# Edge terms of layer 0 fetched by SyncE, and each layer's last superblock in two units

**Profiler page.** The page is one execution under the profiler, slowest core; times in us unless marked ns, Lnnn a source line. Parts: engine busy times, 40 slices in busy tenths (PEclk is TensorE's granted clock), DMA queues, the critical chain, the costliest instruction groups (busy, mean ns, idle before and its releaser), DMA issues.

```text
span 6486.8 us, 155930 instructions
## 1 busy us (share of the span) xinstructions
PE 4106.8 (63%) x20821; PEld 3482.8 (54%) x20822; DVE 3571.8 (55%) x13782; ACT 1925.6 (30%) x6111; POOL 4618.2 (71%) x4862
## 2 busy tenths in 40 slices
PE   7777777787775446655556656644666555566564
PEld 7777777776774334444444444433444444444443
DVE  4555555555565545555555555564555555555557
ACT  2344334434432222222222222222222222222223
POOL 6677777777777277777777777727777777777772
PEclk6577666668665655555555555565555555555555
DMA  6444444444432122222222222212222222222221
GB/s 212 121 137 139 149 134 134 138 134 140 143 121 83 44 80 81 88 88 81 81 82 81 80 87 81 81 44 80 81 81 88 87 81 81 82 81 80 87 80 56
DMA packets 298585, 633.34 MB, mean 98 GB/s; under 512 B 124323, under 2 KB 171997, under 8 KB 298061
## 3 DMA queue, kind: packets, MB, share of 16 engines
q0 software_dynamic: 159152, 318.99, 17.8%
q1 hardware_dynamic: 77605, 198.31, 8.8%
q10 hardware_dynamic: 61304, 111.49, 5.2%
HBM read 604.84 MB, written 23.53 MB: 97 GB/s over the span
## 4 chain that ended last, share of the span: by engine, by line
POOL 47%; issue 21%; PE 19%; DVE 7%; ACT 3%; DMA 2%; DVEq 1%; ACTq 1%; POOLq 0%; SPq 0%
POOL ring L482 47%; PE bank L687 9%; PE bank L568 5%; PE bank L577 3%; ACT ring L918 2%; PE bank L632 1%; DVE hot L1225 1%; DMA rdall<-rdrows 1%; DVE nodes L1220 1%; DVEq L1220 1%; DMA ring<-table,ixs 1%; DVE nodes L1005 1%; DVE stats L1013 0%; DVE hbuf L1058 0%; DVE ring L1194 0%
## 5 line engine op out<-in xcount | busy, mean ns | idle before, releaser
L482 POOL DMA_INDIRECT ring<-table,ixs x4798 | 4554.8, 949 | 1711.2 <-issue 1683.4
L687 PE MATMUL bank<-ring,hot 128*128 x9672 | 2588.8, 435 | 503.4 <-DVE hot L1225 240.4
L687 PEld LDWEIGHTS bank<-ring,hot 128*128 128x128 f32 x9672 | 2115.3, 307 | 734.5 <-issue 724.6
L1220 DVE TENSOR_TENSOR nodes<-nodes,bank 128x134 f32 x4836 | 1425.2, 295 | 1321.5 <-PE bank L687 931.8
L918 ACT ACTIVATE ring<-ring,wcol x4836 | 1452.3, 388 | 148.3 <-DVE ring L1194 140.6
L1225 DVE TENSOR_SCALAR hot<-iota_row,rdcol 128x128 f32<-128x128 f32 x4836 | 1384.2, 305 | 77.0 <-issue 40.3
L907 ACT ACTIVATE wrow<-diff 62x128 f32<-62x128 f32 x78 | 24.1, 309 | 3376.9 <-DVE diff L1182 3376.9
L632 PE MATMUL bank<-dsplit,hot_t 128*128 x4836 | 707.3, 183 | 354.4 <-issue 105.0
L632 PEld LDWEIGHTS bank<-dsplit,hot_t 128*128 128x128 bf16 x4836 | 534.3, 116 | 643.0 <-issue 563.6
L645 PE MATMUL bank<-ident,scol 128*62 128x128 f32 x78 | 30.7, 393 | 997.1 <-DVE scol L1144 997.1
L645 PEld LDWEIGHTS bank<-ident,scol 128*62 128x62 f32 x78 | 10.0, 129 | 1001.5 <-issue 1001.5
(11 more groups left out here) (198 smaller groups left out, 1486.4 us busy)
## 6 DMA issues: line engine op xcount, KB each, us to landing
rdall<-rdrows SPq DMA_DIRECT2D x158, 992.0 KB
ea<-in_edge_attr ACTq DMA_DIRECT2D x197, 512.0 KB
ring<-table SPq DMA_DIRECT2D x4864, 0.5 KB
ring<-table,ixs POOLq DMA_INDIRECT x4798
table<-hbuf SPq DMA_DIRECT2D x36, 256.0 KB, 2.3
strow<-struct SPq DMA_DIRECT2D x80, 77.5 KB
tirow<-tirows SPq DMA_DIRECT2D x54, 93.0 KB
tnat<-tcol ACTq DMA_DIRECT2D x195, 12.0 KB
```

The lines of the kernel that those rows point to most:

```text
L482: p.indirect_dma_start(ring[:, h * G + k, 0:ROW], None, table, bass.IndirectOffsetOnAxis(ixs[:, h, k:k + 1], 0))\
L687: t.matmul(visit_sum(u), hot[:, u % 8, :], ring[:, bass.ds(h * G + q * HG + u, 1), :], start=True, stop=True)\
L1220: v.tensor_tensor(own, own, visit_sum(u), ALU.add)\
```

**Starting point.**

- time, median of 3: 6484.12 us (6484.07 to 6490.69)
- profiled execution: its time, its span: 6488.84 us, 6486.8 us
- busy: GpSimd, TensorE, VectorE, ScalarE: 71%, 63%, 55%, 30%
- gathers of table rows (GpSimd, L482): 4798, 949 ns each, idle before them 1711.2 us, of it 1683.4 "issue"
- idle of VectorE before it stages an index list (L1080): 737.6 us, of it 727.1 until a gather landed
- TensorE's granted clock: 0.5 to 0.7 of full speed

**Task.**

```python
def layer(h_in, p):
    Wl, asl, adl, Wel, ael, bl, gl, bel = p
    h = h_in @ Wl
    a = (h @ asl)[src_f] + (h @ adl)[dst_f] + ea_f @ (Wel @ ael)
    a = jnp.where(a > 0, a, 0.2 * a)
    m = jax.ops.segment_max(a, dst_f, num_segments=n)
    ea = jnp.exp(a - m[dst_f])
    denom = jax.ops.segment_sum(ea, dst_f, num_segments=n)
    alpha = ea / denom[dst_f]
    out = jax.ops.segment_sum(h[src_f] * alpha[:, None], dst_f, num_segments=n) + bl
    mu = jnp.mean(out, axis=-1, keepdims=True)
    var = jnp.var(out, axis=-1, keepdims=True)
    out = (out - mu) * jax.lax.rsqrt(var + 1e-05) * gl + bel
    return (out, None)
...
h, _ = jax.lax.scan(layer, x, (W, att_src, att_dst, W_e, att_edge, bias, ln_gamma, ln_beta))
...
x = _layernorm(x + h, axis=-1)
```

**Change tried.** In layer 0, from the third superblock on, SyncE loads the superblock's chunk numbers (from a new DRAM array `vchunk`, written once in the setup) and fetches the 62 rows of edge terms by one DMA each, instead of one indirect gather by GpSimd. SyncE fetches table rows only in layers 1 and 2, so GpSimd gathers all 62 visits of layer 0's superblocks. The last superblock of each layer is handled as two units of 31 visits, each with a chain of its own; the second unit uses the other half of the double buffers for its masks, and has its own semaphore for gathers. The gather of the last, empty visit is dropped (1611 visits in 1612 places).

```diff
+                    def load_chunks(m_sb):
+                        sp.wait_ge(s["spix_loaded"], 16 * (m_sb - 2) + 1)
                         sp.sem_inc(s["sp_paused"], 1)
-                        sp.dma_start(spix[:, :], vsrc[bass.ds(m_sb * G + G - 1, 1), :]).then_inc(s["spix_loaded"], 16)
-
-                    def fetch_rows(g, order):
+                        sp.dma_start(spix, vchunk[0:1, bass.ds(m_sb * G, GW)]).then_inc(s["spix_loaded"], 16)
+
+                    def fetch_t(m_sb, h, stored):
+
+                        for b in range(2):
+                            sp.wait_ge(t_stored[b], 16 * stored[b])
+                            sp.sem_inc(s["sp_paused"], 1)
+                        sp.wait_ge(s["spix_loaded"], 16 * (m_sb - 2) + 17)
+                        sp.sem_inc(s["sp_paused"], 1)
+                        for r0 in range(0, G, 8):
+                            some = fetch[r0 % 16:r0 % 16 + 8]
+                            sp.load(some, rpix[0:1, 0, r0:r0 + 8])
+                            for r in range(r0, min(r0 + 8, G)):
+                                row = sp.snap(some[r - r0], min_val=0, max_val=NCH - 1)
+                                sp.dma_start(traw[r:r + 1, h, :], tnat[bass.ds(row, 1), :]).then_inc(t_gathered[h], 16)
+
+                    def load_sources(order, m_sb, h):
+                        sp.wait_ge(s["rpix_loaded"], 16 * order + 1)
+                        sp.sem_inc(s["sp_paused"], 1)
+                        sp.dma_start(rpix[:, h, :], vsrc[bass.ds(m_sb * G + G - 1, 1), :]).then_inc(s["rpix_loaded"], 16)
+
+                    def fetch_rows(g, order, h):
 
                         sp.wait_ge(s["slots_free"], 2 * g + 2)
                         sp.sem_inc(s["sp_paused"], 1)
-                        sp.wait_ge(s["spix_loaded"], 16 * order + 17)
+                        sp.wait_ge(s["rpix_loaded"], 16 * order + 17)
                         sp.sem_inc(s["sp_paused"], 1)
                         for r0 in range(0, P, 8):
                             some = fetch[r0 % 16:r0 % 16 + 8]
-                            sp.load(some, spix[0:1, r0:r0 + 8])
+                            sp.load(some, rpix[0:1, h, r0:r0 + 8])
                             for k in range(8):
                                 row = sp.snap(some[k], min_val=0, max_val=N - 1)
-                                sp.dma_start(ring[r0 + k:r0 + k + 1, G - 1, 0:ROW], table[bass.ds(row, 1), :])\
-                                    .then_inc(rows_fetched[k % 2], 16)
+                                sp.dma_start(ring[r0 + k:r0 + k + 1, h * G + G - 1, 0:ROW], table[bass.ds(row, 1), :])\
+                                    .then_inc(rows_fetched[h][k % 2], 16)
+
+                    def stored_for(m_sb):
+                        items = (m_sb + 1) * (EPS_ // 2)
+                        return [items + (EXTRA + 2) // 2, items + (EXTRA + 1) // 2]
...
+                    def load_tail(with_t):
+                        sp.dma_start(strow[0:HG, 0, :], struct[VT:NV, :]).then_inc(struct_loaded[0], 16)
+                        for f in range(2):
+                            sp.dma_start(flags[:, 0, f, 0:HG], perv[f:f + 1, VT:NV]).then_inc(struct_loaded[0], 16)
+                        if with_t:
+                            load_tail_ti()
+
+                    def load_tail_ti():
+                        sp.dma_start(tirow[0:HG, 0, :], tirows[VT:NV, :]).then_inc(ti_loaded[0], 16)
...
+                    with nc.allow_non_contiguous_dma("1664 numbers of chunks, once"):
+                        sp.dma_start(vchunk[0, :].rearrange("(b r) -> r b", r=P), cvb[:, :]).then_inc(z["chunks_stored"], 16)
...
                         m_sb = 2 * pr + h
                         if isinstance(l, int):
                             store_ti(m_sb, h)
-                        sp.wait_ge(s["struct_used"], l * NSB + m_sb + 1)
+                            load_chunks(m_sb + 2)
+                        sp.wait_ge(s["struct_used"], l * NU + m_sb + 1)
                         load_rows(m_sb + 2, h, not isinstance(l, int))
-                        if h == 0:
-                            load_sources(l * NP2 + pr, m_sb + 2)
+                        inner = not isinstance(l, int)
+                        order = (l - 1) * 1 * NP2 + 1 * (pr + 1) + h
+                        if inner and h < 1:
+                            load_sources(order, m_sb + 2, h)
                         for q in range(2):
                             next_rd(l, m_sb + 1, m_sb + 2, q)
-                        if h == 0:
-                            fetch_rows(l * NSB + m_sb + 2, l * NP2 + pr)
-
-                    with sp.Fori(0, NP2 - 1) as pr:
+                        if inner and h < 1:
+                            fetch_rows(l * NSB + m_sb + 2, order, h)
+
+                    with sp.Fori(0, EPAIRS) as pr:
                         for h in range(2):
                             superblock(0, pr, h)
-                    for h in range(2):
-                        store_ti(NSB - 2 + h, h)
-                        sp.wait_ge(s["struct_used"], NSB - 2 + h + 1)
-                        load_rows(h, h, False)
-                        if h == 0:
-                            for q in range(2):
-                                next_rd(0, NSB - 1, 0, q)
+                            fetch_t(2 * pr + h + 2, h, stored_for(2 * pr + h + 2))
+                    with sp.Fori(EPAIRS, NP2 - 1) as pr:
+                        for h in range(2):
+                            superblock(0, pr, h)
+                            fetch_t(2 * pr + h + 2, h, T_STORES)
+                    store_ti(NSB - 2, 0)
+                    sp.wait_ge(s["struct_used"], NSB - 1)
+                    load_tail(False)
+                    for q in range(2):
+                        next_rd(0, NSB - 1, 0, q)
+                    store_ti(NSB - 1, 1)
...
-                    def superblock(l, pr, h, fresh_wait, slots=None):
+                    def superblock(l, pr, h, last=False):
                         m_sb = 2 * pr + h
                         g = l * NSB + m_sb
+                        slots = G - (NV - NVIS) if last else G if isinstance(l, int) or h >= 1 else G - 1
                         pool.wait_ge(s["index_staged"], g + 1)
-                        for k in range(slots or G - 1 + h):
+                        for k in range(slots):
                             if k % HG == 0:
 
                                 pool.wait_ge(s["slots_free"], 2 * g + 1 + k // HG)
                                 pool.sem_inc(s["pool_paused"], 1)
                             p.indirect_dma_start(ring[:, h * G + k, 0:ROW], None, table,
                                                  bass.IndirectOffsetOnAxis(ixs[:, h, k:k + 1], 0))\
-                                .then_inc(gathered[h], 16)
-                        if fresh_wait is not None:
-
-
-                            for b in range(2):
-                                pool.wait_ge(t_stored[b], 16 * fresh_wait[b])
-                            pool.wait_ge(s["chunk_staged"], m_sb + 1)
-                            pool.sem_inc(s["pool_paused"], 1)
-                            p.indirect_dma_start(traw[:, h, :], None, tnat, bass.IndirectOffsetOnAxis(cvs[:, h:h + 1], 0))\
-                                .then_inc(t_gathered[h], 16)
-
+                                .then_inc(tail_gathered if last and k >= HG else gathered[h], 16)
...
-                        items = (h + 1) * (EPS_ // 2)
-                        superblock(0, 0, h, [items + (EXTRA + 2) // 2, items + (EXTRA + 1) // 2], G)
-                    with pool.Fori(1, EPAIRS + 1) as pr:
+                        superblock(0, 0, h)
+                        for b in range(2):
+                            pool.wait_ge(t_stored[b], 16 * ((h + 1) * (EPS_ // 2) + (EXTRA + 2 - b) // 2))
+                        p.indirect_dma_start(traw[:, h, :], None, tnat, bass.IndirectOffsetOnAxis(cvi[:, h:h + 1], 0))\
+                            .then_inc(t_first[h], 16)
+                    with pool.Fori(1, NP2 - 1) as pr:
...
+                    def last_pair(l):
+                        superblock(l, NP2 - 1, 0, False)
+                        for q in range(2):
+                            chain(l * NU + NSB - 1 + q, 1 - q, HG)
+                            visits(l, NP2 - 1, 1, q, False, False)
...
+                    def chain(l, pr, h, fresh, part=None):
+
+                        whole, tail = part is None, part == 1
+                        n = G if whole else HG
+                        b = 1 - h if tail else h
+                        q0 = HG if tail else 0
+                        unit = 2 * pr + h + (1 if tail else 0)
+                        gu, gs = l * NU + unit, l * NSB + 2 * pr + h
                         pair = l * NP2 + pr + 1
-                        first = (2 * pr + h) * G
-                        link = Chain(dve, s["dve_links"], l * PER_LAYER + TOP_LINKS + (2 * pr + h) * SB_LINKS)
```

(204 more changed lines are left out.)

317 lines of the change are left out of this document (104 added, 213 removed).

**Estimate beforehand.** It took visits with edge work to set layer 0's pace, with gather waits only in its last three superblocks. 6484 - 24 (layer 0) - 10 (layers 1 and 2) = 6450, a smoother SyncE making it 6448 us; range 6428 to 6474.

**Effect.** Run time stayed within half a per cent, down by 0.39%.

| | before | after |
|---|---|---|
| median of 16 runs each | 6490.43 us (6483.98 to 6509.71) | 6469.85 us (6441.26 to 6504.38) |
| ratio, 95% interval | | 0.9961 (0.9948 to 0.9974) |
| profiled execution's span | 6486.8 us | 6468.2 us |

The change is about 0.4% faster, 25 us by the ratio (the medians lie 20.6 us apart), where 36 us was forecast. The runs of after spread over 63 us, those of before over 26 us, of which none is under 6483.98 us.

The account below looks back on a forecast made before the run.

Parts of the forecast that it names:

- Faster, by 36 us, to 6448 us: Whole kernel: 6448 us from 6484, with 6428 to 6474 us holding it 8 times in 10; faster by over 0.2%: 0.87.
- Layer 0 gains 24 us, because the three waits for gathers at its end (34.4 us) vanish: Last three superblocks of layer 0: nearly all 34.4 us of gather waits go, less 9.4 us chain and about 1 us restart.
- Each of layers 1 and 2 gains 4.9 us at its end: Last superblock of layers 1 and 2: VectorE starts 15.3 us earlier and pays 10.4 us for a second chain; 4.9 us each.
- The second chain: Last superblock of each layer, split in two units: one more VectorE chain, 9.4 us and about 1 us of restart.
- SyncE's 62 fetches take 32 us a superblock and come in time: Layer 0's edge work: 62 row fetches by SyncE take 32 us in every superblock of about 77 us, a more even load.
- A smoother SyncE may give a few us more: SyncE's more even load of fetches: a few us beyond the sum of 6450 us, so 6448 us.
- The store of chunk numbers costs a microsecond or two: Setup: storing the chunk numbers may cost a microsecond or two.
- Slower, if a fetch of 1.5 KB cost SyncE twice a table row of 0.5 KB: SyncE: 62 fetches take 64 us, some 24 superblocks become 7 us longer, about 6620 us; chance of slower 0.06.

**Why the prediction was partly right.**

- **Faster, by 36 us, to 6448 us.** Right in its direction, and inside the range of 6428 to 6474 us at its upper end: 6490.43 to 6469.85 us in 16 runs each, ratio 0.9961 (0.9948 to 0.9974), which is 25 us. That it lies so near is in part luck: 24 us were expected of layer 0, which gave about 4, and 10 us of layers 1 and 2, which gave about 21.
- **Layer 0 gains 24 us, because the three waits for gathers at its end (34.4 us) vanish.** This step failed. The waits did vanish, and from the end of the edge work to layer 1 the profiled kernel gained 39.4 us. But the 22 superblocks with edge work before them took 1743.8 us in place of 1705.2 us. The prediction took their pace from one execution as a constant. It is TensorE's pace at the clock that it is granted: superblocks of the same 390 matmuls took 70.2 us at a mean clock of 0.77 and 90.3 us at 0.50. The profiled execution of before had a good draw, 77.5 us a superblock at 0.68, and GpSimd, which needed 78.6 us where TensorE had less to do, fell behind; three later profiles had 78.7 to 79.3 us at 0.64 or 0.65, one of them with GpSimd's and SyncE's part of the change undone. In that one the waits for GpSimd's gathers were gone as well, and two of the three lay ahead of the superblock that is split, so there TensorE's slower pace had removed them. The 34.4 us were those of one execution in which TensorE was quick, and less work for GpSimd was not needed to be rid of most of them.
- **The main cause of the measured outcome** is that the gain comes from the two units at the layers' ends (10.5 and 10.2 us in layers 1 and 2 of the profiled executions, which leaves 4 of the 25 us to layer 0, less than the 8 us by which the measured ratio is uncertain), and that taking work off GpSimd in layer 0 is worth nothing measurable, since at a granted clock of 0.64 or 0.65 TensorE bounds that stretch. With the units alone and the fetch of edge terms put back as before, the kernel took 6467.76 us (ratio 0.9963, 0.9950 to 0.9976), the whole change beside it 6477.65 us (0.9978, 0.9963 to 0.9992); at an equal mean clock of 0.552 both are at 6465 us and before is at 6491.5 us. When three of four small edge products were left out of TensorE's work, the changed kernel was 54.8 us faster than the kernel before with the same cut: GpSimd's savings exist, and here another engine stands ahead of them.
- **Each of layers 1 and 2 gains 4.9 us at its end.** Right mechanism, too small: 10.5 and 10.2 us. At the end of layer 1 VectorE starts 15.3 us earlier, as forecast. The second chain was charged 9.4 us and 1 us of restart and cost 8.6 us in all, as 9.4 us had included 0.76 us of idle time ahead of the first one-hot. And the visits were taken to stay as they were; from the end of the chain they took 45.8 us before and 42.4 us after. Why they are 3.4 us shorter stays open. It is not TensorE's clock: 31 visits took 21.1 to 21.5 us at granted clocks from 0.58 to 0.73 in two profiles of after.
- **SyncE's 62 fetches take 32 us a superblock and come in time.** Right: 32.07 us, and VectorE never waited for a fetched row. **A smoother SyncE may give a few us more**: not seen; at an equal clock the superblocks are as long as before. **The store of chunk numbers costs a microsecond or two**: the first chain began 3.0 and 4.1 us later in two profiles of after, and no later with the store undone, but 3.2 us earlier in the changed kernel with three of four small edge products left out than in the kernel before with the same cut, so its price stays open.
- **Slower, if a fetch of 1.5 KB cost SyncE twice a table row of 0.5 KB**: it costs the same 0.52 us.

The Trainium skill, "TensorE: Matmul & The Clock Gate", section "HAM oscillation — how this bites in real kernels", tells of a kernel whose TensorE stands idle briefly between groups of matmuls and whose clock swings between half and full. The trace agrees in the swing: from superblock to superblock the mean granted clock lay between 0.50 and 0.82 here.

What stays open is why one execution is granted more than another. The fetch of edge terms was not run without the two units; its worth is the difference between two kernels. Nor is it known how long the edge work of before takes in a typical run: its runs show only their total, and there is one profile.

**What to carry to other kernels.**

When two engines are within a few per cent of each other in a stretch, relieving the one that shows as back-to-back busy buys only the distance to the other. Look at whether the consumer waits at all there; in layer 0 it did not, in 12 superblocks of 12. A pace that TensorE sets is a range, not a number: read the granted clock beside it, and let a second execution say how far it moves before adding it up. And idle time late in a layer can be the slack that hides this range: here the median got better and the spread of 16 runs wider, from 26 us to 63 us. That the lost slack is what widened it fits the runs and was not tested by itself.

**What the runs showed of the hardware.**

- Equal superblocks of 390 matmuls in neighbouring positions ran at a mean granted clock of 0.50 and 0.77 (90.27 and 70.23 us), TensorE being busy 83% and 80% of them. 0.50 is its lower level, 1.2 GHz, throughout; 0.77 is a mix of both levels.
- SyncE's issue of a single-row DMA costs the same for a row of 1.5 KB (62 in 32.07 us) as for one of 0.5 KB (128 in 66.89 us): 0.52 us.
- Once the edge work is over, the pace of the visits did not follow TensorE's clock: at the end of layer 1, 31 visits took 21.1 and 21.3 us at granted clocks of 0.66 and 0.73 in one profile of after, and 21.3 and 21.5 us at 0.58 and 0.66 in another.
